# Another order of the instructions at the beginning and the end of a fused recurrence and int8-product kernel, on all five queues

### Which function is being tuned?

```python
lam = sigmoid(log_lambda_raw)
x_b = einsum('btd,ed->bte', x, Wb) + bb
h = linear_recurrence(lam, (1 - lam) * x_b)      # h[t] = lam*h[t-1] + values[t]
z = einsum('btd,ed->bte', h, Wc) + bc + x
z = (z - mean(z)) / sqrt(var(z) + 1e-5) * gamma + beta
x = layernorm(x + z)
# second layer: rows of x and columns of rhs are quantised to int8 by absmax / 127
y = layernorm(x + int8_matmul(x, rhs))           # x, y: 8 x 8192 x 1024
```

### What does the change do?

Only the order of steps in the lists ahead of and behind the loop is changed, on all five queues; the steps themselves and the loop stay as they are. One constant says whose list makes the low parts of B11, VectorE's or GpSimd's: it was GpSimd's and is now VectorE's. The longest hunks are cut here; the rest of them is of the same kind.

```diff
@@ -26,7 +26,7 @@
-ON_GPSIMD = ('B11', 'B21')
+ON_GPSIMD = ('B21',)
@@ -237,59 +237,59 @@
                 ).then_inc(S[f"d_y{n % 2}"], 16)
 
 load_wb(0, 0)
+load_wc("B11", 0)
+load_wc("B11", 1)
+load_wb(1, 0)
 load_wc("B21", 0)
-load_wb(1, 0)
-load_wc("B11", 0)
+load_wc("B22", 0)
 load_wb(2, 0)
-load_wc("B11", 1)
 load_wb(3, 0)
-load_wc("B22", 0)
+load_wc("B22", 1)
 load_wb(4, 0)
 load_wc("B21", 1)
 load_wb(5, 0)
+load_row(bcr, 2, "d_bc")
 load_wb(6, 0)
 load_wc("B12", 0)
 load_wb(7, 0)
-load_wc("B22", 1)
 load_wb(0, 1)
 load_wb(1, 1)
 load_wc("B12", 1)
 load_wb(2, 1)
 load_wb(3, 1)
+load_rhs(0)
 load_wb(4, 1)
+load_x(0)
 load_wb(5, 1)
 load_wb(6, 1)
+load_rhs(1)
 load_wb(7, 1)
 load_xt(1)
-load_rhs(0)
-load_row(bcr, 2, "d_bc")
-load_rhs(1)
-load_x(0)
 load_rhs(2)
+load_x(1)
+load_row(gam, 0, "d_gamma")
+load_rhs(3)
+load_xt(2)
+load_rhs(4)
+turn_rhs(0)
+load_x(2)
 load_row(bet, 1, "d_beta")
-load_rhs(3)
-load_x(1)
-load_rhs(4)
-load_xt(2)
-turn_rhs(0)
-load_row(gam, 0, "d_gamma")
 turn_rhs(1)
 load_rhs(5)
-load_x(2)
 turn_rhs(2)
...
@@ -308,13 +308,13 @@
...
 store_y(2 * NP - 8)
 store_y(2 * NP - 7)
+turn_q(2 * NP - 6)
 load_x(2 * NP - 3)
-turn_q(2 * NP - 6)
 load_x(2 * NP - 2)
 turn_q(2 * NP - 5)
+load_x(2 * NP - 1)
 store_y(2 * NP - 6)
 store_y(2 * NP - 5)
-load_x(2 * NP - 1)
 turn_q(2 * NP - 4)
 turn_q(2 * NP - 3)
 store_y(2 * NP - 4)
@@ -403,46 +403,44 @@
                     ).then_inc(S["wl_" + n], 1)
 
 wc_low("B21", 0)
-wc_low("B11", 0)
-wc_low("B11", 1)
 wc_low("B21", 1)
+x_bc(0)
+low(0, "A11")
 sum3(0)
-low(0, "A11")
 low(0, "S3")
 sum1(0)
 low(0, "A12")
 sum2(0)
-x_bc(0)
 low(0, "S2")
 low(0, "S1")
+x_bc(1)
 low(0, "A22")
 sum4(0)
-x_bc(1)
...
@@ -627,8 +625,8 @@
 third(0, 0)
 product(1, 5)
 third(0, 1)
+product(1, 6)
 begin(3)
-product(1, 6)
 third(1, 0)
 begun(3)
 third(1, 1)
@@ -677,11 +675,11 @@
 product(NP - 1, 3)
 product(NP - 1, 4)
 third(2 * NP - 4, 0)
+product(NP - 1, 5)
 third(2 * NP - 4, 1)
-product(NP - 1, 5)
+product(NP - 1, 6)
 third(2 * NP - 3, 0)
 third(2 * NP - 3, 1)
-product(NP - 1, 6)
 third(2 * NP - 2, 0)
 third(2 * NP - 2, 1)
 third(2 * NP - 1, 0)
@@ -899,137 +897,139 @@
 
 constants()
 low_wb(0, 0)
+one_less()
+low_x0(0)
+low_x0(1)
 low_wb(1, 0)
+wc_low("B22", 0)
 low_wb(2, 0)
+low_x0(2)
 low_wb(3, 0)
-low_x0(0)
-wc_low("B22", 0)
+low_x0(3)
 low_wb(4, 0)
-low_x0(1)
-low_x0(2)
-low_x0(3)
-one_less()
+wc_low("B11", 0)
+wc_low("B11", 1)
 low_wb(5, 0)
 low_x0(4)
+wc_low("B22", 1)
+low_x0(5)
 low_wb(6, 0)
-low_x0(5)
 low_x0(6)
 wc_sum("T1", 0)
+low_wb(7, 0)
 wc_sum("T3", 0)
 wc_low("T1", 0)
-low_wb(7, 0)
 low_x0(7)
 wc_sum("T2", 0)
+low_wb(0, 1)
 wc_sum("T4", 0)
-low_wb(0, 1)
-wc_low("T3", 0)
-low_wb(1, 1)
 wc_low("T2", 0)
+scan(0, 0)
 wc_sum("T1", 1)
 wc_low("T4", 0)
+low_wb(1, 1)
+wc_low("T1", 1)
 low_wb(2, 1)
-scan(0, 0)
+wc_sum("T3", 1)
+wc_sum("T2", 1)
 low_wb(3, 1)
 scan(0, 1)
-wc_low("T1", 1)
-wc_sum("T2", 1)
 low_wb(4, 1)
-wc_sum("T3", 1)
 scan(0, 2)
+wc_sum("T4", 1)
+scan(0, 3)
+wc_low("T3", 0)
 low_wb(5, 1)
-wc_low("T2", 1)
-scan(0, 3)
+keep(0, 0)
+rhs_max(0)
 low_wb(6, 1)
+low_wb(7, 1)
 wc_low("T3", 1)
-low_wb(7, 1)
-wc_low("B22", 1)
 scan(0, 4)
 scan(0, 5)
 low_x(1, 0)
 low_x(1, 1)
 scan(0, 6)
-wc_sum("T4", 1)
+wc_low("T2", 1)
 scan(0, 7)
-rhs_max(0)
-keep(0, 0)
+evict(0, 0)
 rhs_max(1)
+rhs_max(2)
 keep(0, 1)
-evict(0, 0)
 rhs_round(0)
+wc_low("T4", 1)
 scan(1, 0)
+rhs_max(3)
+rhs_round(1)
+scan(1, 1)
+rhs_max(4)
 evict(0, 1)
-scan(1, 1)
-rhs_max(2)
+rhs_round(2)
+evict(0, 2)
 scan(1, 2)
-rhs_round(1)
-wc_low("T4", 1)
+rhs_round(3)
 scan(1, 3)
-keep(1, 0)
-evict(0, 2)
-rhs_max(3)
 evict(0, 3)
-rhs_max(4)
-evict(0, 4)
-scan(1, 4)
-rhs_round(2)
-scan(1, 5)
...
@@ -1074,80 +1074,80 @@
...
-resid3(2 * NP - 6)
-scan(NP - 1, 6)
-eps3(2 * NP - 5)
+bias3(2 * NP - 6)
 evict(NP - 2, 5)
 mean1(2 * NP - 4)
-bias3(2 * NP - 6)
+scan(NP - 1, 5)
+norm1(2 * NP - 4)
+scan(NP - 1, 6)
+resid1(2 * NP - 4)
+evict(NP - 2, 6)
 scan(NP - 1, 7)
-norm1(2 * NP - 4)
+mean1(2 * NP - 3)
 scaled(2 * NP - 5, 0)
-evict(NP - 2, 6)
-mean1(2 * NP - 3)
 scaled(2 * NP - 5, 1)
 resid3(2 * NP - 5)
-resid1(2 * NP - 4)
+evict(NP - 1, 0)
 bias3(2 * NP - 5)
-evict(NP - 1, 0)
-evict(NP - 1, 1)
 norm1(2 * NP - 3)
+keep(NP - 1, 0)
 scale(2 * NP - 4)
 resid1(2 * NP - 3)
+evict(NP - 1, 1)
+eps3(2 * NP - 4)
 round_q(2 * NP - 4)
 evict(NP - 1, 2)
 scale(2 * NP - 3)
+evict(NP - 1, 3)
+eps3(2 * NP - 3)
+evict(NP - 1, 4)
 round_q(2 * NP - 3)
-eps3(2 * NP - 4)
-evict(NP - 1, 3)
+evict(NP - 1, 5)
 scaled(2 * NP - 4, 0)
-evict(NP - 1, 4)
+mean1(2 * NP - 2)
 scaled(2 * NP - 4, 1)
 resid3(2 * NP - 4)
-evict(NP - 1, 5)
-eps3(2 * NP - 3)
+norm1(2 * NP - 2)
+evict(NP - 1, 6)
+bias3(2 * NP - 4)
+mean1(2 * NP - 1)
 scaled(2 * NP - 3, 0)
-bias3(2 * NP - 4)
-mean1(2 * NP - 2)
-keep(NP - 1, 0)
 scaled(2 * NP - 3, 1)
 resid3(2 * NP - 3)
-norm1(2 * NP - 2)
+resid1(2 * NP - 2)
 bias3(2 * NP - 3)
-resid1(2 * NP - 2)
-evict(NP - 1, 6)
-mean1(2 * NP - 1)
+norm1(2 * NP - 1)
 scale(2 * NP - 2)
-norm1(2 * NP - 1)
 resid1(2 * NP - 1)
 round_q(2 * NP - 2)
+keep(NP - 1, 1)
 scale(2 * NP - 1)
 round_q(2 * NP - 1)
+scaled(2 * NP - 2, 0)
 eps3(2 * NP - 2)
-eps3(2 * NP - 1)
-scaled(2 * NP - 2, 0)
 scaled(2 * NP - 2, 1)
 resid3(2 * NP - 2)
 scaled(2 * NP - 1, 0)
-keep(NP - 1, 1)
+eps3(2 * NP - 1)
 scaled(2 * NP - 1, 1)
 bias3(2 * NP - 2)
 resid3(2 * NP - 1)
@@ -1278,118 +1278,118 @@
     e.activation(lam[:], lam[:], AF.Sigmoid).then_inc(S["a_lam"], 1)
 
 columns()
+wc_high("B11", 0)
+wc_high("B11", 1)
+high_wb(0, 0)
+decay()
 high_x0(0)
-decay()
+high_wb(1, 0)
+high_x0(1)
+wc_high("B22", 0)
 wc_high("B21", 0)
-high_x0(1)
-high_wb(0, 0)
-high_wb(1, 0)
-high_wb(2, 0)
-wc_high("B11", 0)
-high_wb(3, 0)
-wc_high("B11", 1)
 high_x0(2)
 high_x0(3)
-wc_high("B22", 0)
+high_wb(2, 0)
+high_wb(3, 0)
 high_wb(4, 0)
 high_x0(4)
...
```

More of the change, by code:

```diff
@@ L281, in prog_sync @@
             load_rhs(6)
+            turn_rhs(4)
             load_rhs(7)
-            turn_rhs(4)
-            load_xt(3)
             turn_rhs(5)
+            scales_out()
             turn_rhs(6)
             load_x(3)
-            load_x(4)
-            scales_out()
+            load_xt(3)
+            scales_in()
             turn_rhs(7)
             turn_q(0)
-            scales_in()
+            load_x(4)
             turn_q(1)
@@ L414, in prog_gpsimd @@
             sum2(0)
-            x_bc(0)
             low(0, "S2")
             low(0, "S1")
+            x_bc(1)
             low(0, "A22")
             sum4(0)
-            x_bc(1)
+            low(0, "S4")
+            sum3(1)
+            low(1, "A11")
+            x_bc(2)
             x_beta(0)
[L422 to L425, removed]
             low(1, "S3")
@@ L428, in prog_gpsimd @@
             sum2(1)
+            low(1, "S1")
             low(1, "A12")
-            low(1, "S1")
+            sum4(1)
             low(1, "S2")
             x_beta(1)
-            sum4(1)
+            low(1, "A22")
             low(1, "S4")
-            low(1, "A22")
             x_bc(3)
@@ L438, in prog_gpsimd @@
             sum3(2)
+            x_beta(3)
+            sum1(2)
+            low(2, "A12")
+            low(2, "S3")
+            sum2(2)
             low(2, "A11")
[L440 to L443, removed]
             low(2, "A22")
-            low(2, "A12")
             for k in range(2, NP - 2):
@@ L461, in prog_gpsimd @@
                 low(k + 1, "A22")
+            x_bc(2 * NP - 4)
             low(NP - 2, "S2")
-            x_bc(2 * NP - 4)
             low(NP - 2, "S1")
@@ L467, in prog_gpsimd @@
             low(NP - 2, "S4")
+            x_beta(2 * NP - 4)
             sum3(NP - 1)
-            x_beta(2 * NP - 4)
+            x_bc(2 * NP - 2)
             x_beta(2 * NP - 3)
             low(NP - 1, "S3")
-            x_bc(2 * NP - 2)
             low(NP - 1, "A11")
             sum1(NP - 1)
+            sum2(NP - 1)
             low(NP - 1, "A12")
-            sum2(NP - 1)
             low(NP - 1, "S2")
@@ L479, in prog_gpsimd @@
             sum4(NP - 1)
+            low(NP - 1, "S4")
             x_bc(2 * NP - 1)
-            low(NP - 1, "S4")
             x_beta(2 * NP - 2)
@@ L662, in prog_tensor @@
             group(NP - 1, 4)
+            third(2 * NP - 6, 0)
             product(NP - 2, 3)
+            third(2 * NP - 6, 1)
+            product(NP - 2, 4)
             group(NP - 1, 5)
-            third(2 * NP - 6, 0)
-            product(NP - 2, 4)
-            third(2 * NP - 6, 1)
+            product(NP - 2, 5)
             group(NP - 1, 6)
-            product(NP - 2, 5)
+            product(NP - 2, 6)
             group(NP - 1, 7)
             third(2 * NP - 5, 0)
-            product(NP - 2, 6)
             third(2 * NP - 5, 1)
@@ L962, in prog_vector @@
-            rhs_max(2)
+            rhs_round(2)
+            evict(0, 2)
             scan(1, 2)
-            rhs_round(1)
-            wc_low("T4", 1)
+            rhs_round(3)
             scan(1, 3)
-            keep(1, 0)
-            evict(0, 2)
-            rhs_max(3)
             evict(0, 3)
```

(257 more changed lines are left out.)

### What did one profiled run look like?

One profiled execution on the slowest core, in us unless ns is written; L12 is line 12 of the kernel. 1 busy time (PEld: TensorE's weight loads), 2 busy tenths in 40 slices (PEclk: granted clock), 3 DMA queues, 4 the chain that ended last, 5 costly groups with the idle time before them and its releaser, 6 DMA issues.

```text
span 1572.4 us, 32126 instructions; the slowest of 8 cores (1556.7 to 1572.8 us)
## 1 busy us (share of the span) xinstructions
PE 1477.6 (94%) x9699; PEld 966.8 (61%) x9856; DVE 1115.3 (71%) x1839; ACT 857.9 (55%) x1423; POOL 752.4 (48%) x488
## 2 busy tenths in 40 slices
PE   3795999999999999999999999999999999999983
PEld 2563666666666666666666666666666666666631
DVE  4985767776777776677677667767766776766875
ACT  3544555455665555565555556565555655555555
POOL 2445454455545454554545455454545444454650
PEclk9998999999999999999999999999999999999997
DMA  6675323223232313322231333223132322323212
GB/s 188 187 159 72 94 67 95 55 81 95 88 87 69 95 49 87 95 88 82 74 94 45 92 90 93 79 77 87 49 95 89 94 70 86 80 56 95 68 54 67
DMA packets 137353, 136.30 MB, mean 87 GB/s; under 512 B 82400, under 2 KB 115168, under 8 KB 137184
## 3 DMA queue, kind: packets, MB, share of 16 engines
q1 hardware_dynamic: 135104, 134.24, 30.9%
q10 hardware_dynamic: 2080, 0.01, 0.1%
HBM read 81.80 MB, written 33.56 MB: 73 GB/s over the span
## 4 chain that ended last, share of the span: by engine, by line
PE 88%; DMA 3%; DVE 3%; issue 3%; ACT 2%; SPq 1%; DVEq 0%; POOL 0%; ACTq 0%; POOLq 0%
PE G L517 35%; PE PX L557 20%; PE M L576 13%; PE PY L557 10%; PE PZ L557 5%; PE G L495 3%; PE G L503 2%; DMA qw<-qT 1%; DMA Z<-wbT 1%; DMA R<-wbT 1%; DVE U L809 0%; ACT junk L1233 0%; DMA qT<-q 0%; DVE Z L759 0%; DVE wbl L843 0%
## 5 line engine op out<-in xcount | busy, mean ns | idle before, releaser
L576 PE MATMUL M<-qw,qT 128*128 128x512 bf16 x937 | 230.2, 383 | 37.7 <-DMA qT<-q 33.1
L1172 ACT ACTIVATE h<-G,omlbb,oml 128x256 f32<-128x256 f32 x251 | 136.7, 559 | 202.4 <-PE G L517 196.3
L342 POOL TENSOR_TENSOR Z<-R,bcr 128x1024 f32<-128x1024 f32 x64 | 153.1, 2392 | 191.7 <-DMA R<-x 188.2
L517 PE MATMUL G<-xl,wbh 128*128 128x256 bf16 x1736 | 225.0, 273 | 0.0
L517 PE MATMUL G<-xh,wbl 128*128 128x256 bf16 x1736 | 225.0, 273 | 0.0
L517 PE MATMUL G<-xh,wbh 128*128 128x256 bf16 x1736 | 225.0, 273 | 0.0
L355 POOL TENSOR_TENSOR hlA<-h,hhA 128x512 bf16<-128x512 f32 x96 | 118.4, 1234 | 204.4 <-ACT hhA L1182 204.4
L517 PEld LDWEIGHTS G<-xh,wbh 128*128 128x128 bf16 x1736 | 169.9, 98 | 64.9
L700 DVE TENSOR_TENSOR_SCAN h<-lam,carry,h 128x256 f32<-128x256 f32 x248 | 199.5, 819 | 1.7 <-issue 1.1
L800 DVE SCALAR_TENSOR_TENSOR U<-M,stat,csr 128x512 f32<-128x512 f32 x128 | 92.9, 743 | 137.0 <-PE M L576 137.0
L576 PEld LDWEIGHTS M<-qw,qT 128*128 128x128 bf16 x1024 | 100.8, 99 | 143.9 <-issue 38.0
(11 more groups left out here) (154 smaller groups left out, 2512.8 us busy)
## 6 DMA issues: line engine op xcount, KB each, us to landing
R<-x SPq DMA_DIRECT2D x64, 512.0 KB, 4.2
y<-U SPq DMA_DIRECT2D x64, 512.0 KB, 3.2
xst<-xT SPq DMA_DIRECT2D x31, 1024.0 KB, 6.6
U<-rhsT SPq DMA_DIRECT2D x6, 512.0 KB, 6.3
Z<-wbT SPq DMA_DIRECT2D x8, 256.0 KB, 10.3
qw<-wcT SPq DMA_DIRECT2D x4, 512.0 KB, 11.0
R<-wbT SPq DMA_DIRECT2D x6, 256.0 KB, 6.2
xst<-xT SPq DMA_DIRECT2D x8, 128.0 KB, 7.4
```

The lines of the kernel that those rows point to most:

```text
L342: e.tensor_tensor(Z[n % 4][:], R[n % 3][:], bcr[:], OP.add).then_inc(S["g_xc"], 1)
L517: ins = e.matmul(bk[:, 0:CT], w[:, k * D + j * 128:k * D + (j + 1) * 128], x[:, k * CT:(k + 1) * CT], start=(i == 0), stop=(i == 23))
L576: ins = e.matmul(M[half][:, 0:512], qT[n % 2][:, k * 128:(k + 1) * 128], qw[:, k * D + half * 512:k * D + (half + 1) * 512], start=(k == 0 ...
L1172: e.activation(h[:, j * CT:(j + 1) * CT], bk[:, 0:CT], AF.Identity, bias=omlbb[:, j:j + 1], scale=oml[:, j:j + 1]).then_inc(S["a_v"], 1)
```

### What were the times without the change?

| | us |
|---|---|
| median of 3 runs (1574.02 to 1574.53) | 1574.47 |
| the profiled execution, its own time | 1574.95 |
| its span on the slowest core (all: 1556.7 to 1572.8) | 1572.8 |
| TensorE busy, matmuls (94% of the span) | 1477.6 |
| VectorE busy (71%) | 1115.3 |
| ScalarE busy (55%) | 857.9 |
| GpSimd busy (48%) | 752.4 |

### What was predicted before the run?

The prediction took TensorE as dense in the steady middle, so only its idle time before about 120 us and after about 1500 us could yield gains: 1574.5 - 1 (head) - 1 (end) = 1572.5 us, range 1567 to 1578.

### What happened to the run time?

About level: a run takes 0.46% less time than it did.

| | us |
|---|---|
| before, median | 1574.53 |
| after, median | 1568.59 |
| ratio after to before, 95% interval | 0.9954 (0.9940 to 0.9967) |
| profiled execution after, its own time | 1568.59 |
| its span on the slowest core | 1567.0 |

What follows compares the result with a forecast made beforehand.

Steps and rivals of the forecast that it cites:

- The eviction and residual work moved ahead of it is off that chain: End: the work moved ahead of the fourth-last row tile's quantisation does not affect the store-to-quantisation chain; end gains 1 us, ±2.
- the last two tiles come 1 us or so sooner: End: only the last two tiles, whose norm now precedes the previous tile's maximum, gain; 1 us, give or take 2.
- the head comes out near 65 us again, with a gain of 1 us, give or take 3: Beginning: Wb's last rest 1.5 to 3 us later, first eviction some 3 us sooner, removing a 1.4 us wait.
- the prediction let the beginning end before about 120 us: Whole run: the change acts only before about 120 us and after about 1500 us, in TensorE's idle time.
- Wb's last blocks behind the rhs loads could push the dense stretch 4 us later, to 1578 us: Beginning, strongest contrary case: rhs loads awaiting T2 and T3, plus bcr's 512 KB before B12, delay VectorE; no separate chance.

### Why was the prediction right in its time and wrong about the end?

The prediction was 1572.5 us with a range of 1567 to 1578. It gave 0.40 to a time within 0.2% of the old one and 0.37 to faster by more than that. The measured 1568.6 us lies in the range, near its lower edge, but the gain was 7.2 us (0.46%) where 2 were forecast: the range was wide enough, and what made most of the gain stood in no term of the sum.

**The main cause.** The end of the kernel carries the gain: with the new order behind the loop alone the kernel took 5.5 us less (3.5 to 7.4), with the new order ahead of the loop alone 0.8 us less (2.5 less to 0.9 more, no difference that can be told from none). In the end a chain of three steps was cut. Before, the last 512 KB of x landed just as VectorE began to round row tile 2 NP - 4; GpSimd's x + bc started in that moment and the rounding took 2.8 us instead of 0.69. VectorE's third eviction of the last chunk stands behind the rounding, so TensorE waited 4.4 to 5.3 us for it in seven of eight cores. And behind a wait of that length it ran the next product at a granted clock of 0.50 to 0.67, 2.3 us lost. In the new order the rounding takes 1.0 to 1.6 us, the wait is 1.0 to 1.7 us, and the clock is 1.00 in all eight cores. From the first third product to the last tiles' third products, which spans the whole loop, it was 1397.1 us before and 1392.9 after in the median core: 4.2 us. TensorE's waits give nearly the same sum: the wait for the eviction is 3.6 us shorter, the stretch behind it 1.9 us (29.8 instead of 31.7), and 1.4 us or so go back in new waits for GpSimd's rests ahead of it.

**What shows it.** Moving only the last load of x ahead of two stores brought the rounding to 0.69 us in every core and gained 2.0 us (0.6 to 3.5); the wait stayed at 2.2 to 3.0 us in seven cores, and four of the eight, the slowest among them, still ran at about half clock behind it. Moving only the eviction ahead of the rounding brought the wait to 0.67 us and gained 2.5 us (0.9 to 3.9); in its two slowest cores GpSimd's operation was still ahead of the rounding, which took 2.8 us, and TensorE then waited 3.9 us for the rounded tile. The kernel before holds the same comparison by chance: in its core 1 the rounding began 0.4 us ahead of GpSimd's operation and took 0.69 us, the wait was 2.1 us, the clock 1.00, and the stretch behind it 29.4 us instead of 31.7. The Trainium skill's page "SBUF — State Buffer", section "SBUF: two separate sides", says that VectorE, in its modes that use two ports, and GpSimd need one shared pair of ports, an exclusive lock which the first to start holds for its whole instruction. The trace agrees: GpSimd's operation from 1517.52 for 2.35 us and then 0.69 us make 1520.56, the rounding that began at 1517.56 ended at 1520.42. No run has both single moves together, and what part the other steps of the new end have (evictions 0 and 1, the store that ends 1.1 us sooner) was not tried by itself.

**The step that failed: "The eviction and residual work moved ahead of it is off that chain", with 1 us, give or take 2, for the whole end.** It measured 5.5 us. The prediction followed one chain in the end, from the store to the quantisation of the fourth row tile from the end. The store was on a chain but not alone on it: that eviction work is what TensorE waited for a second time. This second wait, for an eviction that was free to run but stood behind the rounding, and the clock it cost were not looked for; both stood in the trace, as a wait of 4.7 us and a clock of 0.91 in the slice from 1520 to 1540 us.

**That the last two tiles come 1 us or so sooner: not borne out.** With the new order of only the last part, in which their norms move ahead, the kernel took 0.9 us more (0.8 less to 2.5 more). That run still had the long wait ahead of the last part. Where the clock is full, this part took 29.8 us in the new order and 29.4 in the old.

**That the head comes out near 65 us again, with a gain of 1 us, give or take 3: it held, with one wait left out.** On core 2, from which the forecast was read, Wb's last rest came 2.0 us later (1.5 to 3 were forecast), TensorE's first product with Wc at 65.6 us instead of 65.1, and the first eviction 4.8 us sooner (3 were forecast). The new beginning alone gained 0.8 us. That the start of the first product is passed on is seen in the cores: the write of the scales goes out 68.8 to 70.0 us behind it in all eight cores of the kernel before, and 49.9 to 50.1 us behind it in all eight after. But the prediction let the beginning end before about 120 us and never named the wait of 15.4 us ahead of the first third product, which ends at 156.5. The page had it: 33.1 us of idle time behind the transposes of q, of which the end's 15.2 us are less than half. A row for a window had been read as the sum for the kernel. With the new order the first third product starts 86 to 89 us behind the first product with Wc, where it was 90 to 94 us on the even cores and 85 on the odd ones.

**What fills the end of the beginning.** Before the change it was a write of 4 KB. The 1024 column scales go out as single values of 4 bytes, the write took 17.7 us on the slowest core and 11.8 to 12.3 on the odd ones, and the transposes behind it in the queue landed with it. So the odd cores were ahead by two things, a first product 3 to 6 us sooner and a write 5 to 8 us shorter. Writing the same bytes in rows of 32, which gives the columns each other's scales, let it land in 1.9 us and made the old kernel 16.8 us faster (14.2 to 19.5), more than twice what the whole reordering gains. The new order sends this write 16 us sooner, but puts a load of 1 MB and one of 512 KB ahead of the last transpose, so the first third product starts at 151.8 to 155.5 us instead of 144.7 to 157.6: the odd cores lose what they had, the even ones gain 2 to 6 us. That those two loads hold the last transpose is read from the order and the 16.85 us; no run took them away.

**That Wb's last blocks behind the rhs loads could push the dense stretch 4 us later, to 1578 us:** on the even cores, which set the time before, it did not come. Three of them started the first product within 0.5 us of the old time, one 3.7 us later. On the odd cores the first product came 4 to 7 us later, which only used up what they were ahead. Whether the rhs loads did that was not tried.

### What carries over to other kernels?

Ask for the waits of the bottleneck engine over the whole run, and find each of them in time, before you judge a reordering; a row for a window is not the sum for the kernel. Compare a core with itself, or like cores with like, when the slowest core is another one after the change. In a tail, look for an operation that is ready but stands in its engine's list behind one that waits or is slowed by a neighbour, and count the clock that the wait behind it costs. Look at tiny transfers ahead of a critical one in the same queue by their time to landing, not by their bytes.

### What did the runs show of the hardware?

- 1024 writes of 4 bytes to memory took 11.8 to 19.9 us to land on the eight cores of the kernel before, 128 writes of 32 bytes 1.4 to 1.9 us, and the DMA transposes issued behind the 4-byte writes landed with them. In each pair of cores the one that sent first took 11.8 to 12.3 us and the other, 3.5 to 5.8 us later, 16.6 to 19.9. The Trainium skill's page "DMA: Bandwidth & Descriptors", in its specifications, asks for at least 512 bytes for full rate, since below it a read-modify-write is done. Both writes lie below that size, so no run here tests it; that such a write also holds up what stands behind it is what the runs add.
- The rounding of 128x1024 from f32 to bf16 took 0.69 us alone, also when a GpSimd operation began 0.15 us behind it, and 2.8 us when it began just behind a 2.35 us operation of GpSimd.
- TensorE's granted clock over 2.7 us behind a wait in the end: 1.00 in all cores with waits of 0.7 to 2.1 us, 0.50 to 0.67 in all with 4.4 to 5.3 us, either way from 2.2 to 3.4 us (0.54 behind 2.23 us, 1.00 behind 2.65 and 3.35 us), and 0.50 to 0.72 in the three with 3.9 us. Section "Part 1: The HAM clock gate (the "warmup" mystery)" of the Trainium skill's page "TensorE: Matmul & The Clock Gate" names the same two levels, 1.2 and 2.4 GHz.
